# Down weights prepared by three GpSimd sums and one cast block instead of two VectorE sums and three cast blocks

**Profile.** The page is one execution under the profiler, slowest core; times in us unless marked ns, Lnnn a source line. Parts: engine busy times, 40 slices in busy tenths (PEclk is TensorE's granted clock), DMA queues, the critical chain, the costliest instruction groups (busy, mean ns, idle before and its releaser), DMA issues.

```text
span 1914.9 us, 25999 instructions; the slowest of 8 cores (1877.3 to 1914.9 us)
## 1 busy us (share of the span) xinstructions
PE 1796.1 (94%) x9212; PEld 810.7 (42%) x9212; DVE 967.3 (51%) x1375; ACT 409.1 (21%) x681; POOL 217.9 (11%) x408
## 2 busy tenths in 40 slices
PE   5569999969999889999999999999999999899998
PEld 5444444424444334444444444444443344344443
DVE  7994705000156646665665666666534656411453
ACT  5752031001100222222222222222213400000000
POOL 9000000000000000011101110101110012111111
PEclk9989999989999999999999999999999999999887
DMA  9999999984265798999898999999878657775475
GB/s 158 157 138 109 111 112 110 157 182 75 56 182 167 129 137 159 150 165 149 165 147 165 153 161 154 163 153 165 148 142 233 234 179 244 245 255 187 150 235 176
DMA packets 123053, 309.01 MB, mean 161 GB/s; under 512 B 28848, under 2 KB 61616, under 8 KB 110768
## 3 DMA queue, kind: packets, MB, share of 16 engines
q0 software_dynamic: 65088, 226.52, 67.5%
q1 hardware_dynamic: 52912, 72.18, 14.1%
q10 hardware_dynamic: 4928, 8.65, 1.3%
HBM read 403.77 MB, written 67.11 MB: 246 GB/s over the span
## 4 chain that ended last, share of the span: by engine, by line
PE 76%; DMA 14%; DVE 5%; issue 2%; POOL 1%; another core or an unknown queue 1%; ACT 0%; DVEq 0%; SPq 0%; POOLq 0%; ACTq 0%
PE pp L1209 28%; PE pp L1371 20%; PE pp L1127 9%; DMA arena<-w2H 8%; PE pp L1156 6%; PE pp L1171 6%; PE pp L1117 3%; DMA arena<-xT 2%; DVE bn L632 2%; DMA ws_scratch<-arena 2%; DMA arena<-ws_scratch 1%; PE pp L1275 1%; PE pp L1178 1%; PE pp L1048 1%
## 5 line engine op out<-in xcount | busy, mean ns | idle before, releaser
L1209 PE MATMUL pp<-arena 128*128 128x512 bf16 x3360 | 741.3, 381 | 14.1 <-DVE arena L789 9.2
L1209 PEld LDWEIGHTS pp<-arena 128*128 128x128 bf16 x3360 | 324.4, 98 | 415.4 <-issue 37.4
L1371 PE MATMUL pp<-arena 128*128 128x512 bf16 x1792 | 423.1, 399 | 10.0 <-DVE arena L912 5.0
L1371 PEld LDWEIGHTS pp<-arena 128*128 128x128 bf16 x1792 | 179.1, 102 | 251.4 <-issue 117.4
L1127 PE MATMUL pp<-arena 128*128 128x512 bf16 x768 | 167.8, 379 | 0.0
L1156 PE MATMUL pp<-arena 128*128 128x512 bf16 x512 | 112.2, 382 | 18.8 <-DMA arena<-wvH 18.8
L767 DVE SCALAR_TENSOR_TENSOR arena<-pp,linv,arena 128x512 f32<-128x512 f32 x32 | 24.0, 751 | 190.0 <-PE pp L1171 190.0
L1127 PEld LDWEIGHTS pp<-arena 128*128 128x128 bf16 x768 | 74.6, 98 | 91.6 <-issue 3.4
L1171 PE MATMUL pp<-arena 128*128 128x512 bf16 x512 | 110.7, 379 | 0.0
L514 ACT COPY arena<-pp 128x512 f32<-128x512 f32 x90 | 52.8, 586 | 220.7 <-PE pp L1209 220.7
L530 ACT ACTIVATE arena<-arena 128x512 bf16<-128x512 f32 x90 | 56.7, 630 | 166.2 <-DVE arena L784 166.2
(11 more groups left out here) (120 smaller groups left out, 1638.6 us busy)
## 6 DMA issues: line engine op xcount, KB each, us to landing
arena<-w_scratch POOLq DMA_DIRECT2D x80, 512.0 KB, 5.8
arena<-w1H POOLq DMA_DIRECT2D x32, 1024.0 KB, 11.3
arena<-w3H POOLq DMA_DIRECT2D x32, 1024.0 KB, 9.2
arena<-ws_scratch POOLq DMA_DIRECT2D x64, 512.0 KB, 4.8
w_scratch<-w2H POOLq DMA_DIRECT2D x48, 512.0 KB, 197.1
arena<-w2H POOLq DMA_DIRECT2D x96, 256.0 KB, 10.6
arena<-xT POOLq DMA_DIRECT2D x32, 512.0 KB, 51.6
ws_scratch<-arena SPq DMA_DIRECT2D x64, 256.0 KB, 7.0
```

The lines of the kernel that those rows point to most:

```text
L1209: mm = e.matmul(dst, wts[:, c, :], mov[:, c, :], start=(k in (1, 2, 5) and c == 0), stop=(c == 7), skip_group_check=True)
L1371: mm = e.matmul(bank[bank_set(o, s) + tc], src[:, tc * 128:(tc + 1) * 128], w2_sb[n % 8][:, c, :], start=(s in (0, 1, 2, 3) and k == 0), s ...
```

**Starting point.**

| what | value |
|---|---|
| time, median of 3 executions (lowest, highest) | 1904.81 us (1903.89, 1909.22) |
| profiled execution: its own time, span of its slowest core | 1916.53 us, 1914.9 us |
| TensorE busy | 1796.1 us (94%) |
| VectorE, ScalarE, GpSimd busy | 967.3, 409.1, 217.9 us |
| TensorE idle before the up and gate products (L1209), before the down products (L1371) | 14.1, 10.0 us |
| mean granted clock, cores 0 to 3; cores 4 to 7 | 0.981 to 0.983; 0.959 to 0.971 |
| software DMA queue (issued by GpSimd) | 226.52 MB, 67.5% of 16 engines' span |

**Reference program.**

```python
def layer(x):                                  # x: [2, 4096, 2048]
    x = x + attn(layernorm(x))
    return x + ffn(layernorm(x))

def attn(h):                                   # 16 heads share one score matrix of rank 64
    qf, kf = h @ Wq.T, h @ Wk.T
    a = softmax(qf @ kf.T)                     # summed over the rank
    return (a @ (h @ Wv.T)) @ Wo.T             # Wv, Wo: [2048, 2048]

def ffn(h):                                    # W1, W3: [8192, 2048]; W2: [2048, 8192]
    hidden = silu(h @ W1.T) * (h @ W3.T)
    hidden = fwht(hidden) / sqrt(8192)         # Walsh-Hadamard transform along 8192
    return hidden @ W2.T
```

**Patch.** DRAM keeps a cast copy of b21 only. GpSimd itself loads b11, b12 and b22 in 32 units and makes three sums from each (t1 = b12 - b11, t3 = b22 - b12, t2 = b22 - t1), which SyncE's queue stores. Units 0 to 17 run in the attention stage, in three buffer sets in the region that the second half of z takes afterwards; units 18 to 31 run in the gate/up stage, one for every second m. The casts of b21 are spread over the weight loads. In the down stage b11 and b22 are streamed from the fp32 weights by casting loads, slot 4 reads the stored t3, and only slot 6 still takes two tiles.

```diff
...
 STREAM = [(o, blk, q) for o in range(2)
-          for blks in (("b11",), ("b21",), ("t2",), ("t1",), ("t2", "b11"), ("b22",), ("b21", "t2"))
+          for blks in (("b11",), ("b21",), ("t2",), ("t1",), ("t3",), ("b22",), ("b21", "t2"))
           for q in range(NQ) for blk in blks]
-SLOT_OF = [s for o in range(2) for s in range(7) for n in range(16 if s in (4, 6) else 8)]
-W2_BLOCKS = {"b11": 0, "b21": 1, "b22": 2}
+SLOT_OF = [s for o in range(2) for s in range(7) for n in range(16 if s == 6 else 8)]
+NT_A = 18
+NT = 32
...
+        z_sb = [carve(R2 + 16 * KB * (1 - i), BF16, 16, 512) for i in range(2)]
...
+        tb = [[carve(R2 + (6 * i + 2 * k) * KB, BF16, 1024) for k in range(3)] for i in range(2)]
+        tb.append([carve(R2 + 12 * KB, BF16, 1024), carve(R2 + 14 * KB, BF16, 1024),
+                   lo_f[1].bitcast(BF16)])
+        tb.append([carve(off, BF16, 1024) for off in (R3 + 8 * KB, R0 + 110 * KB, R0 + 118 * KB)])
...
-            for o in range(2):
-                for k, src in enumerate((0, 2, 3)):
-                    for q in range(NQ):
-                        e.dma_start(out=w2_dram[o, k, q, :, :], in_=w2H[o, src, q, :, :]).then_inc(s_conv, 16)
+
+            def cast_b21(n):
+                e.dma_start(out=w2_dram[n // 8, n % 8, :, :], in_=w2H[n // 8, 2, n % 8, :, :]).then_inc(s_conv, 16)
+
+            def load_t(u):
+                o, q, half = u // 16, (u // 2) % 8, u % 2
+                i = t_set(u)
+                if u == 0:
+                    e.wait_ge(s_K, 28)
+                elif 3 <= u < NT_A:
+                    e.wait_ge(s_tst[i], 48 * (u // 3))
+                elif u == NT_A:
+                    e.wait_ge(s_xst[0], 48)
+                    e.wait_ge(s_xst[1], 48)
+                elif u > NT_A:
+                    e.wait_ge(s_tst[3], 48 * (u - NT_A))
+                for k, src in enumerate((0, 1, 3)):
+                    e.dma_start(out=tb[i][k], in_=w2H[o, src, q, :, half * 1024:(half + 1) * 1024]
+                                ).then_inc(s_tld[i], 16)
+
+            def t_sums(u):
+                i = t_set(u)
+                b11, b12, b22 = tb[i]
+                e.wait_ge(s_tld[i], 48 * (u // 3 + 1 if u < NT_A else u - NT_A + 1))
+                e.tensor_tensor(b11, b12, b11, ALU.subtract).then_inc(s_tb, 1)
+                e.tensor_tensor(b12, b22, b12, ALU.subtract).then_inc(s_tb, 1)
+                e.wait_ge(s_tb, 3 * u + 1)
+                e.tensor_tensor(b22, b22, b11, ALU.subtract).then_inc(s_tb, 1)
+
+            load_t(0)
+            load_t(1)
+            for u in range(NT_A):
+                if u + 2 < NT_A:
+                    load_t(u + 2)
+                t_sums(u)
...
             e.wait_ge(s_ST, 32)
             load_wv(0)
             load_wv(1)
+            for n in range(4):
+                cast_b21(n)
             e.wait_ge(s_ay, 20)
             load_wo(0)
+            cast_b21(4)
+            cast_b21(5)
             load_wo(1)
             e.wait_ge(s_ay, 24)
+            cast_b21(6)
+            cast_b21(7)
             load_wo(2)
             load_wo(3)
...
-                if m >= 2:
-                    load_t(m - 2)
-            load_t(30)
-            load_t(31)
+                if m >= 4 and m % 2 == 0 and NT_A + (m - 4) // 2 < NT:
+                    t_sums(NT_A + (m - 4) // 2)
+                if m >= 3 and m % 2 == 1 and NT_A + (m - 3) // 2 < NT:
+                    load_t(NT_A + (m - 3) // 2)
+                if m % 4 == 2:
+                    cast_b21(8 + m // 4)
             for n, (o, blk, q) in enumerate(STREAM):
                 if n == 0:
                     e.wait_ge(s_lp, p_count(NM - 1, 4))
-                    e.wait_ge(s_conv, 16 * 48)
+                if n == 8:
+                    e.wait_ge(s_conv, 16 * 16)
                 if n == 16:
-                    e.wait_ge(s_tst, 32 * 32)
+                    for k in range(3):
+                        e.wait_ge(s_tst[k], 48 * (NT_A // 3))
+                    e.wait_ge(s_tst[3], 48 * (NT - NT_A))
                 if n >= 8:
                     of, bf, qf_ = STREAM[n - 8]
                     s = SLOT_OF[n - 8]
-                    if s in (4, 6) and bf == "t2":
-                        e.wait_ge(s_w2t, 16 * of + (0 if s == 4 else 8) + qf_ + 1)
+                    if s == 6 and bf == "t2":
+                        e.wait_ge(s_w2t, 8 * of + qf_ + 1)
                     else:
                         e.wait_ge(s_quad, quad_count(of, s, qf_))
-                src = (w2_dram[o, W2_BLOCKS[blk], q, :, :] if blk in W2_BLOCKS
-                       else ws_dram[o, ("t1", "t2").index(blk), q, :, :])
+                src = {"b11": w2H[o, 0, q, :, :], "b22": w2H[o, 3, q, :, :], "b21": w2_dram[o, q, :, :],
+                       "t1": ws_dram[o, 0, q, :, :], "t3": ws_dram[o, 1, q, :, :],
+                       "t2": ws_dram[o, 2, q, :, :]}[blk]
                 e.dma_start(out=w2_sb[n % 8].rearrange("p c o -> p (c o)"), in_=src).then_inc(s_w2[n % 8], 16)
...
+            def store_t(u):
+                o, q, half = u // 16, (u // 2) % 8, u % 2
+                cols = slice(half * 1024, (half + 1) * 1024)
+                i = t_set(u)
+                e.wait_ge(s_tb, 3 * u + 3)
+                for k in range(3):
+                    e.dma_start(out=ws_dram[o, k, q, :, cols], in_=tb[i][k]).then_inc(s_tst[i], 16)
+
+            for u in range(NT_A):
+                store_t(u)
...
+                if hf == 1:
+                    for k in range(3):
+                        e.wait_ge(s_tst[k], 48 * (NT_A // 3))
                 for dc in range(16):
                     e.wait_ge(s_ay, 16 * hf + dc + 1)
                     b = 4 + dc if dc < 4 else dc % 4
-                    e.copy(z_sb[:, dc, hf * 512:(hf + 1) * 512], bank[b]).then_inc(s_z, 1)
+                    e.copy(z_sb[hf][:, dc, :], bank[b]).then_inc(s_z, 1)
...
             for m in range(NM):
+                if m >= 3 and m % 2 == 1 and NT_A + (m - 3) // 2 < NT:
+                    store_t(NT_A + (m - 3) // 2)
...
-            def t_sums(u):
-                e.wait_ge(s_tld, 48 * (u + 1))
-                e.tensor_tensor(tb[1], tb[1], tb[0], ALU.subtract).then_inc(s_tb, 1)
-                e.wait_ge(s_tb, 2 * u + 1)
-                e.tensor_tensor(tb[2], tb[2], tb[1], ALU.subtract).then_inc(s_tb, 1)
...
                     l_out(m, 2, 11, 1, 4)
                     gated(m, 11)
-                    t_sums(m - 1)
                 l_out(m, 3, 12, 3, 5)
...
             def w_diff(o, s, q):
-                x, y = (("t2", "b11") if s == 4 else ("b21", "t2"))
-                nx, ny = stream_index(o, s, q, x), stream_index(o, s, q, y)
-                dst = stream_index(o, s, q, "b11" if s == 4 else "b21")
+                nx, ny = stream_index(o, s, q, "b21"), stream_index(o, s, q, "t2")
                 e.wait_ge(s_w2[nx % 8], 16 * (nx // 8 + 1))
                 e.wait_ge(s_w2[ny % 8], 16 * (ny // 8 + 1))
-                e.tensor_tensor(w2_sb[dst % 8], w2_sb[nx % 8], w2_sb[ny % 8], ALU.subtract).then_inc(s_w2t, 1)
+                e.tensor_tensor(w2_sb[nx % 8], w2_sb[nx % 8], w2_sb[ny % 8], ALU.subtract).then_inc(s_w2t, 1)
 
             def prepare(o, s, q):
-                if s in (4, 6):
+                if s == 6:
...
-                blk = ("b11", "b21", "t2", "t1", "b11", "b22", "b21")[s]
+                blk = ("b11", "b21", "t2", "t1", "t3", "b22", "b21")[s]
                 n = stream_index(o, s, q, blk)
                 if c == 0:
-                    if s in (4, 6):
-                        e.wait_ge(s_w2t, 16 * o + (0 if s == 4 else 8) + q + 1)
+                    if s == 6:
+                        e.wait_ge(s_w2t, 8 * o + q + 1)
                     else:
                         e.wait_ge(s_w2[n % 8], 16 * (n // 8 + 1))
                     if s in (3, 4, 5):
...
```

More of the change, by code:

```diff
@@ L53, in build_program @@
     x2_dram = nc.dram_tensor("x2_scratch", [OWN, D], F32, kind="Internal").ap()
-    w2_dram = nc.dram_tensor("w2_scratch", [2, 3, 8, 128, 4 * 512], BF16, kind="Internal").ap()
-    ws_dram = nc.dram_tensor("ws_scratch", [2, 2, 8, 128, 4 * 512], BF16, kind="Internal").ap()
+    w2_dram = nc.dram_tensor("w2_scratch", [2, 8, 128, 4 * 512], BF16, kind="Internal").ap()
+    ws_dram = nc.dram_tensor("ws_scratch", [2, 3, 8, 128, 4 * 512], BF16, kind="Internal").ap()
     h1_dram = nc.dram_tensor("h1_scratch", [128, 64, 512], BF16, kind="Internal").ap()
@@ L108, in build_program @@
         yT = [carve(R2 + 16 * KB * i, BF16, 16, 512) for i in range(2)]
-        z_sb = carve(R2, BF16, 16, OWN)
+        z_sb = [carve(R2 + 16 * KB * (1 - i), BF16, 16, 512) for i in range(2)]
         y2s = {k: carve(R2 + 8 * KB * (k - 1), BF16, 8, 512) for k in (1, 2, 3, 4)}
@@ L118, in build_program @@
         hs = [carve(R1 + (24 + 4 * i) * KB, BF16, 4, 512) for i in range(2)]
-        tb = [carve(off, BF16, 1024) for off in (R3 + 8 * KB, R0 + 110 * KB, R0 + 118 * KB)]
```

(25 more changed lines are left out.)

**Predicted.** The prediction took TensorE, busy 94% of the span, as the bound, so only its waits count. Early loss of 50 us and later gain of 14: 1904.8 + 50 - 14, rounded to 1938 us, range 1872 to 1965.

**Effect.** The edit cost 4.6% of the run time.

| | before | changed |
|---|---|---|
| median | 1905.69 us (4 executions) | 1994.58 us (1993.95 to 1995.86, 4 executions) |
| profiled execution: own time, span of its slowest core | 1916.53 us, 1914.9 us | 1993.95 us, 1992.4 us |
| time relative to before | 1 | 1.0465, 95% interval 1.0447 to 1.0483 |

The changed kernel is 89 us slower. Medians are of all executions; those in which a die ran at a lower clock, and so some per cent longer, are left out of every ratio and of the range of executions given with it. The page of the changed kernel is of core 2. These are three of its groups for TensorE (line, engine, operation, shapes, count; then busy us and mean ns; then idle time before it and what ended most of it), with the VectorE group that grew most and GpSimd's loads of the units. L1238, L1156 and L1185 are L1209, L1127 and L1156 of before; L1238 answers to the first row.

The account below looks back on a forecast made before the run.

Parts of the forecast that it names:

- The direction: Whole kernel: slower given 0.61, same 0.07, faster 0.32.
- the first mechanism: Attention stage: GpSimd works through 18 units in program order, and the second half's z evictions wait for their stores.
- The step that failed: Gate/up stage: VectorE no longer waits for the t loads, so most of L1209's 14.1 us of idle time goes.
- the size of the z wait: Attention stage: stores end about 359 us, TensorE can run to 323 us, a new wait of about 36 us.
- A sum on GpSimd: Units' sums: assumed three times VectorE's 0.69 us, 2.1 us each; the skill's figure gives 2.2 us.
- The waits for stores in between: Attention stage: GpSimd waits 6 us for the stores of the unit before, counted 15 times.
- The wv wait: Before wv 2: it lands at 461 us, TensorE arrives at 428, the wait grows from 18.5 to about 33 us.
- The relief itself: Gate/up stage: VectorE freed from waiting for the t loads, counted as 14 us less.
- The down stage as a draw: Down stage: fewer streamed tiles and fp32 tiles taken to cancel, no change in time.

**Why the prediction was wrong.**

The forecast was slower, 1938 us, within 1872 to 1965; the change gave 1994.6 us, 89 us more than before, and so nearly three times the forecast loss of 33 us. The direction and the first mechanism held. The step that failed is the one for the gate/up stage: it was to give back 14 us and cost 27 (core 2 in both traces). The second miss is the size of the z wait, TensorE's wait until ScalarE may move the second half of the score-weighted sums z out of PSUM into the space that GpSimd's buffers hold: all stages ahead of gate/up were to lose 50 us and lost 69. The down stage cost 3 us, so that core 2 lost 99 us in all.

**Main cause: GpSimd's 18 units in the attention stage were stored too late.** The prediction said that a unit on GpSimd is a serial chain (three issues, three sums, the wait for the stores of the unit before), and that the second half's z evictions must wait for the last store. This is what happened: TensorE stood 74.4 us for them. With the sums of a unit put ahead of the next loads, so that the wait hid behind them, this wait fell to 14.0 us on core 2 and the kernel from 1.0465 of the kernel before to 1.0219 (1941.3 us), about 47 us.

**A sum on GpSimd.** The prediction assumed 2.1 us; 2.14 was measured. An estimate from the 4497 ns for 2048 fp32 elements that the Trainium skill, "GPSIMD Engine Reference", section "Performance versus the Vector engine", gives was 2.2 us, and the trace agrees. Against VectorE's 0.69 us it is a factor of 3.1 for bf16.

**The size of the z wait: 36 us forecast, 74.4 measured.** The prediction put the last store at 359 us; it landed at 394.7. The waits for stores in between were sized well (15 of them, 92.4 us against 90). Two terms were too small. The last store was put at 6 us and took 24.6, as the wv loads, casts and wo loads were issued right behind it. And the issue of three loads at 139.7 us took 14.6 us rather than 1.6, while VectorE ran its 30 normalizations (129 to 153 us); on the eight cores it took 13.6 to 16.4 us. The Trainium skill, "SBUF — State Buffer", section "SBUF: two separate sides", says of a DMA issued by GpSimd that its descriptors can't be written while VectorE runs an operation in a two-port mode; the trace agrees in time, the issue ending at 154.3 us and the normalizations at 153.1, but no run shows in which mode they ran. Of these two terms the first turned out to be harmless: with the transfers held back until the stores had landed, the last store took 5.3 us and the z wait was 24 us shorter (19 of them by the store), and the wait for the third block of wv weights (wv 2) was 24 us longer.

**The wv wait: forecast to grow by 14 us, it fell by 6** (18.1 to 12.0 us). Wv 2 did land late, at 480.5 us instead of the 461 forecast (a sum that starts from 355 us for the last store, where the prediction's own is 359). But TensorE itself came at 469 us, not 428, because of the longer z wait. The two sizes are tied: a miss in one comes back in the other.

**The failed step: "Later VectorE no longer waits for the t loads; most of L1209's 14.1 us of idle time goes".** L1209 is the up and gate products in the kernel before, and the t loads are those of the weight blocks for the sums. The prediction counted VectorE's relief and, without a reason, put at nothing what GpSimd's sums would do to VectorE there. While GpSimd makes its three sums, VectorE's two-input sums stand: in ten of the 14 units one of them until GpSimd's third is done, 7.2 us instead of 0.69, and in the first four units three of them for 2.4 to 2.6 us each. TensorE then waits 2.4 to 2.8 us or 1.2 us (29.6 us in all, where the kernel before waited 14 us in this stage), and after nine of the ten longer waits it runs at the lower clock for some us (mean matmul 385 instead of 380 ns, 12 to 16 us). The stage took 27 us more than before instead of 14 less. With VectorE making these sums itself, 29 us of more work for it, the stage took 45.5 us less than in the changed kernel, and the whole kernel 1.0234 of the kernel before (1948.1 us). The Trainium skill, "SBUF — State Buffer", section "SBUF: two separate sides", calls the port pair shared by VectorE and GpSimd an exclusive lock, which a VectorE instruction with two SBUF inputs contends for when GpSimd's reads SBUF, and which whoever starts first holds for the whole instruction. The trace agrees on the first four units, where the engines alternate. It differs on the other ten: VectorE's sum started 0.38 us ahead of GpSimd's first, and was held all the same, over three of GpSimd's in a row. Why it loses its place there no run shows.

**The relief itself was real.** In the kernel with both edits, unit sums before the next loads and the last 14 units' sums on VectorE, the gate/up stage is 17.5 us shorter than before, a little more than the 14 us that the prediction gave it. VectorE then makes 42 sums for the units in it, instead of 64 before.

**The down stage as a draw.** The prediction took fewer tiles and fp32 tiles to cancel. Measured on core 2: 438.3 us from its first matmul to the end before, 441.2 changed, 437.4 to 442.5 in the four kernels made from the changed one. This step held.

With both edits the kernel took 1903.7 us, a ratio of 0.999 (0.994 to 1.004) to the kernel before, so these two causes account for the loss. What then keeps the change from a gain is mostly a new wait in the attention stage: on core 2 17 us of TensorE for normalizations of VectorE that run beside GpSimd's first units, on the eight cores 10 to 23 us for these and for the z evictions together; that part is read from the traces and was not tested by taking it away.

**What to carry to other kernels.**

Work moved to an engine that was idle isn't free: look at which instructions of its neighbour will run at the same time, and whether TensorE waits for those. Look also at more than one meeting of the two: here a start of VectorE's sum 0.12 us earlier or later went with the difference between a wait of 1.2 us with no loss of clock and one of 2.4 us or more with it. Where one engine loads, computes and waits for stores in program order, put the wait behind the next piece of compute rather than ahead of it: here that one swap of two lines took a unit from 13.4 to between 8.5 and 12 us and gave about 47 us. And before shortening the wait that ends last, see what stands next behind it: 24 us taken from the z wait came back as 24 us of waiting for weights.

**What the runs showed of the hardware.**

- VectorE's two-input bf16 sum of 128x1024 was held for 7.2 us while GpSimd ran three such sums back to back (6.3 us) and got no turn between them, though it had started 0.38 us ahead of the first: so in ten of the 14 units, on all eight cores. In the other four VectorE's sum started 0.50 us ahead and took its 0.68 us, and the next three went one beside each of GpSimd's, at 2.4 to 2.6 us each.
- A single-input VectorE normalization (128x2048 bf16) took 809 ns alone, and 1895 ns on average (core 2, 32 of them) where 30 of them ran beside GpSimd's units, with the waits for stores hidden behind sums.
- GpSimd's issue of three loads took 14.6 us instead of 1.6 while VectorE ran those normalizations back to back. Which of the two engines was held differed: in the changed kernel GpSimd on all eight cores (13.6 to 16.4 us), in the kernel with both edits GpSimd on one core (16.7 us, the last normalization started at 158.3 us), VectorE on four (no issue over 2.2 us, last start at 179.8 to 196.4 us) and both in part on three.
- A short stop of TensorE could cost more than its length: after four waits of 1.24 or 1.25 us the granted clock stayed at 1.00, after nine of ten waits of 2.38 to 2.75 us it was 0.57 to 0.67 over the next 4 us. The 29.6 us of waits came with 12 to 16 us of slower matmuls.
- A 256 KB store on SyncE's queue, 4.0 us at the median in the attention stage, took 24.6 us when 1 MB of wv loads, eight casts and the wo loads were issued from 1 us before it to 6 us after it, and at most 5.3 us when they were held back.
